# Moving 38 of 48 weight-block subtractions from GpSimd to VectorE in a two-layer metaformer kernel

## The edit

The first ten low parts (those of slots below 0) stay on Pool. The other 38 are made by VectorE, one slot later in its order than they had been in Pool's, and ahead of the mixers' work of the same slot. They count on a semaphore of their own, `lo_late`, for which TensorE and the storing queue wait. To have that semaphore, two others are merged into `zeroed`.

```diff
+    EARLY = sum(1 for slot, _, _, _ in splits if slot < 0)
-        consts, ind_zero, up_zero, up_loaded, up_ready_m = (
-            sem("consts"), sem("ind_zero"), sem("up_zero"), sem("up_loaded"), sem("up_matrix"))
+        consts, zeroed, up_loaded, up_ready_m = (
+            sem("consts"), sem("zeroed"), sem("up_loaded"), sem("up_matrix"))
+        def low_there(eng, r):
+            if r < EARLY:
+                eng.wait_ge(lo_done, r + 1)
+            else:
+                eng.wait_ge(lo_late, r + 1 - EARLY)
# SyncE
-            sp.wait_ge(ind_zero, 1)
+            sp.wait_ge(zeroed, 1)
             def store_parted(r):
-                sp.wait_ge(lo_done, r + 1)
+                low_there(sp, r)
             def first_expert():
-                sp.wait_ge(lo_done, len(splits))
+                low_there(sp, len(splits) - 1)
-            sp.wait_ge(up_zero, 1)
+            sp.wait_ge(zeroed, 2)
# GpSimd
             def low_parts():
-                for r, (slot, q, n, i) in enumerate(splits):
+                for r, (slot, q, n, i) in enumerate(splits[:EARLY]):
# TensorE
             def block_ready(q):
-                    pe.wait_ge(lo_done, split_of[q] + 1)
+                    low_there(pe, split_of[q])
# VectorE
+            def low_parts():
+                for r, (slot, q, n, i) in enumerate(splits[EARLY:], EARLY):
+                    yield slot + PART + 1
+                    v.wait_ge(hi_done, r + 1)
+                    to = ring[:, i % RING, :, :]
+                    v.tensor_tensor(to[:, 1, :], raw[:, i % RING, 1, :], to[:, 0, :].bitcast(f32), ALU.subtract)\
+                        .then_inc(lo_late, 1)
             beside = [Beside(part) for part in (
-                patch(0, 0, FIRST), ...
+                low_parts(), patch(0, 0, FIRST), ...
```

More of the change, by code:

```diff
@@ L338, in metaformer @@
         ring_stored, w0_loaded = ring_of("ring_stored", RING), ring_of("w0_loaded", RING)
-        hi_done, lo_done, used = sem("hi_done"), sem("lo_done"), sem("used")
+        hi_done, lo_done, lo_late, used = sem("hi_done"), sem("lo_done"), sem("lo_late"), sem("used")
         rm_loaded, rm_free, xr_ready, xn_hi, xn_ready = (
@@ L1387, in link @@
                 v.wait_ge(dve, steps[0])
-            v.memset(ind[:, :, :], 0.0).then_inc(ind_zero, 1)
-            v.memset(upS[:, :, :], 0.0).then_inc(up_zero, 1)
+            v.memset(ind[:, :, :], 0.0).then_inc(zeroed, 1)
+            v.memset(upS[:, :, :], 0.0).then_inc(zeroed, 1)
             link(v.memset(half_neg[:, :], -0.5))
@@ L1806, in add_down @@
                 v.tensor_tensor(dst, dst, PS[:, 2 * c:2 * c + 2, 0:FN], ALU.add).then_inc(dn_added, 1)
+            def low_parts():
[5 more added lines that the diff above has]
+                        .then_inc(lo_late, 1)
             beside = [Beside(part) for part in (
-                patch(0, 0, FIRST), mixer(0, 0, FIRST + 29, dense), patch(0, 1, FIRST + 27, 0.7), mixer(0, 1, 6, dense),
+                low_parts(), patch(0, 0, FIRST), mixer(0, 0, FIRST + 29, dense), patch(0, 1, FIRST + 27, 0.7), mixer(0, 1, 6, dense),
                 patch(1, 0, FFN, 0.45), mixer(1, 0, FFN + 13, tight))]
```

## The computation

```python
x = x + conv0(layernorm_channels(x))          # pool to 3x3 tokens, projections, scan, upsample
t = tokens(x)
t = t + ffn0(layernorm(t))                    # 4 experts, token i goes to expert i % 4:
    # gu = x4 @ gate_up[e]; inter = silu(gate) * up; out = inter @ down[e]
x = images(t)
x = x + conv1(layernorm_channels(x))
t = tokens(x)
t = t + ffn1(layernorm(t))                    # 8 experts, top 2 of a router
```

## Where the time went without the edit

| | |
|---|---|
| time, median of 3 | 1192.97 us (1192.59 to 1206.85) |
| profiled execution | 1200.3 us, span 1198.1 us |
| TensorE (PE) busy | 1043.6 us, 87% |
| VectorE (DVE) busy | 739.0 us, 62% |
| ScalarE (ACT) busy | 476.4 us, 40% |
| GpSimd (POOL) busy | 383.6 us, 32% |
| mean granted clock | 0.933 |

### One profiled run, no edit

How to read it: one execution, slowest core, us unless ns; L and a number is a source line. 1 busy time by engine, 2 the same in 40 slices (tenths; PEclk the granted TensorE clock), 3 DMA queues, 4 the chain that set the end, 5 groups by cost and what they waited for, 6 DMA issues and landing times. The chain is left out here.

```text
span 1198.1 us, 18118 instructions
## 1 busy us (share of the span) xinstructions
PE 1043.6 (87%) x5916; PEld 876.2 (73%) x5916; DVE 739.0 (62%) x1411; ACT 476.4 (40%) x987; POOL 383.6 (32%) x302
## 2 busy tenths in 40 slices
PE   6877789678888998789978999798978999999986
PEld 4555688668887697679977768666867888888864
DVE  5776758987848575877685434575558334444327
ACT  3372227422323326315612433742662344443333
POOL 1104515434343203102102333442342443333421
PEclk9976889889989999899989999899998999999995
DMA  8426738656779357455754456463591589996568
GB/s 281 151 67 254 240 108 293 233 196 208 248 267 337 123 189 248 136 184 190 278 202 158 141 195 224 167 241 105 192 322 58 204 318 326 358 341 209 192 247 301
DMA packets 94661, 261.59 MB, mean 218 GB/s; under 512 B 10040, under 2 KB 48408, under 8 KB 78704
## 3 DMA queue, kind: packets, MB, share of 16 engines
q1 hardware_dynamic: 59800, 173.78, 40.7%
q0 software_dynamic: 14624, 48.64, 11.5%
q10 hardware_dynamic: 20152, 38.02, 10.0%
HBM read 168.59 MB, written 91.82 MB: 217 GB/s over the span
## 5 line engine op out<-in xcount | busy, mean ns | idle before, releaser
L652 POOL TENSOR_TENSOR sb_ring<-sb_raw,sb_ring 128x1024 fp32r<-128x1024 f32 x48 | 127.4, 2663 | 233.8 <-ACT sb_ring L1219 205.9
L712 PE MATMUL ps<-sb_xnH,sb_ring 128*128 128x288 f32 x512 | 165.1, 322 | 21.0 <-DVE sb_sg L1795 15.0
L675 POOL DMA_INDIRECT y_dram<-sb_ysb,sb_target x86 | 87.1, 1013 | 241.6 <-ACT sb_ysb L1304 224.4
L1005 PE MATMUL ps<-sb_w,sb_xtH 128*128 x344 | 152.5, 443 | 13.6 <-DVE sb_hh L1847 12.7
L713 PE MATMUL ps<-sb_xnH,sb_ring 128*128 128x288 f32 x512 | 156.6, 306 | 0.0
L714 PE MATMUL ps<-sb_xnL,sb_ring 128*128 128x288 f32 x512 | 156.1, 305 | 0.0
L1840 DVE TENSOR_TENSOR sb_xtL<-ps,sb_xtH 128x512 fp32r<-128x512 f32 x86 | 59.4, 691 | 143.6 <-ACT sb_xtH L1284 143.5
L1007 PE MATMUL ps<-sb_w,sb_xtH 128*128 x344 | 138.2, 402 | 0.0
L1006 PE MATMUL ps<-sb_w,sb_xtL 128*128 x344 | 137.6, 400 | 0.0
L712 PEld LDWEIGHTS ps<-sb_xnH,sb_ring 128*128 128x128 f32 x512 | 101.5, 198 | 27.0 <-DVE sb_sg L1795 16.6
L666 POOL DMA_INDIRECT sb_xs<-xn_dram,sb_source x86 | 87.9, 1022 | 54.2 <-DVE sb_source L1751 28.6
(11 more groups left out here) (246 smaller groups left out, 2325.1 us busy)
## 6 DMA issues: line engine op xcount, KB each, us to landing
w_dram<-sb_ring SPq DMA_DIRECT2D x48, 1024.0 KB, 5.1
sb_w<-w_dram SPq DMA_DIRECT2D x48, 1024.0 KB, 7.2
sb_ring<-w_dram SPq DMA_DIRECT2D x24, 1024.0 KB, 6.4
sb_raw<-in_w_ffn SPq DMA_DIRECT2D x24, 512.0 KB, 5.8
sb_raw<-in_w_ffn SPq DMA_DIRECT2D x48, 256.0 KB, 4.7
sb_X<-in_x SPq DMA_DIRECT2D x16, 576.0 KB, 8.7
sb_g<-y_dram ACTq DMA_DIRECT2D x18, 512.0 KB, 8.2
xn_dram<-sb_XN ACTq DMA_DIRECT2D x14, 512.0 KB, 5.3
```

Of the source, the lines that this page charges most:

```text
L652: pool.tensor_tensor(to[:, 1, :], raw[:, i % RING, 1, :], to[:, 0, :].bitcast(f32), ALU.subtract)\
L675: pool.indirect_dma_start(y_dram[h], bass.IndirectOffsetOnAxis(ap=target[:, h, m:m + 1], axis=0), ysb[:, r, :], None).then_inc(y_stored[r] ...
L712: pe.matmul(out_ap, w[0], xh, start=start, stop=False)
L1005: pe.matmul(PS[:, 1, :], xtH[:, i % 2, k, :], wh, start=k == 0, stop=False)
```

## A guess before measuring

TensorE was taken to set the pace, mostly waiting for VectorE. From 1193 us, 6 us of added waits and 7 us of gain from Pool gave 1192 us, 8 times in 10 between 1178 and 1208 us.

## On the chip

Change in run time: -0.91%.

The changed kernel takes 1184.92 us (median of 8 runs, 1182.29 to 1191.39); the kernel before, run beside it, 1195.07 us. The ratio is 0.9909 with a 95% interval of 0.9884 to 0.9933: 0.9% faster, some 11 us, clear of noise and within 2%. The profiled execution took 1185.06 us; that of the kernel before, 1200.3 us, was some 5 us slower than its median, so differences between the two traces are that much too large.

What follows compares the result with a forecast made beforehand.

Steps and rivals of the forecast that it cites:

- the relief: VectorE's two-SBUF-tile operations speed up once Pool's subtractions go: 0.53 us on each of 12 subtractions, 26 us in all.
- the step from busy time to the path: From 210 to 450 us most of VectorE's net 20 us falls into idle gaps; 6 us lands on TensorE's waits.
- VectorE's added work: 38 subtractions moved from Pool to VectorE at 1.2 us each: 46 us more work.
- The rows of waits: TensorE's waits at the expert layer's matmuls: 31.6 us gate product, 25.2 low hidden part, 9.7 Pool's low weight parts.
- The strongest way to slower: From 210 to 330 us VectorE, 83% full, becomes the bottleneck: 30 us more, 1223 us; slower by over 2% 0.09.
- late low parts: Rival in the follow-up experiments: Pool delivered low weight parts late, delaying the store and next block; no chance given.
- Pool's order: Rival in the follow-up experiments: powers of the norms and scan's products stood behind Pool's subtractions; no chance given.

## Looking back

### Why the prediction was right, and which term was too small

The range held: 1178 to 1208 us forecast, 1184.92 measured, within 2% as expected. The centre, 1192 us, was 7 us high: it had one microsecond of gain where there were 10 to 11. The range held although the relief was sized too small and the step from busy time to the path was wrong in kind; that the centre still came within 7 us was in part luck.

**The main cause.** The kernel became 0.9% faster (ratio 0.9909, 0.9884 to 0.9933) because Pool's 38 wide subtractions no longer stop VectorE's operations on two SBUF tiles. With Pool subtracting again beside the changed kernel at the same places, three short subtractions of constants for each and waited for by nobody, it took 1206.5 us, 1.7% more than with the change. With Pool held busy for 2.96 us at the same 38 places by a power of 14 columns it took 1189.3 us, a loss whose interval overlaps the change's. So it is the wide access to SBUF and not the occupied engine.

**VectorE's added work was sized right.** The prediction took 1.2 us for a 128x1024 subtraction and 46 us for 38; the trace has 1.25 and 47.4 us.

**The relief was the mis-sized term.** The prediction read it off one instruction, a 128x1152 subtraction of 1.35 us at best and 1.88 in the mean, and took 26 us in all; the trace shows 44.6 us. The low hidden part gave back 11.4 us (633 to 454 ns), the scan 6.7 us (2309 to 1738 ns), the shifted and the low normalised rows 6.1 and 5.7 us. The scan was not named in the prediction, though the kernel before shows that 2.3 us is not its own length: its 24 instructions took from 1.33 to 3.53 us with a median of 1.36. (Its row is not a clean measure of these 38 subtractions: with three short ones put back in the place of each it stayed at 1.64 us.) So VectorE's net was +3 us and not +20.

**The step from busy time to the path was wrong.** The prediction took added work and relief as one sum of busy time, 20 us net, and put 6 us of it, three tenths, on TensorE's waits, on the ground that most falls into gaps. Against that it put 7 us of gain, half of a 9.7 us wait for Pool and what hangs on it. The runs show two prices in its place. With VectorE's late subtractions cut to 32 columns (and the low weight parts replaced by the high ones) the kernel took 1167.5 us, ratio 0.9742: 39 us of added work cost 20 us, half of it. From the kernel before to that one, with neither engine's late subtractions, it is 31 us of gain, and most of that is relief, as said below. By the intervals of the ratios both are good to about 5 us. The difference, 11 us, is what was measured for the change. So VectorE's busy time rose by 3 us and the kernel still became faster. Were all of the 31 us relief, each of its 44.6 us would have been worth 0.7 us on the path, against 0.5 for the added work; that difference is an estimate within the spread of the ratios.

**The rows of waits were read at twice their size.** The prediction had TensorE waiting 31.6 us for the gate product, 25.2 for the low hidden part and 9.7 for Pool. Those rows count most stops twice, at the weight load and at the matmul. The matmuls alone waited 15.0, 11.7 and 4.5 us, so half of 9.7 was by chance near the whole of the true wait. That wait was to go; in its place came one of 9.4 us for VectorE's low parts. What fell were the waits for the gate product and the low hidden part, together from 26.7 to 15.2 us. I put that down to relief in short operations that TensorE stands waiting for.

**The strongest way to slower did not come.** Thirty microseconds more were to come from VectorE as the bottleneck between 210 and 330 us. It is busy 99.5 us of 120 there before and 100.9 after: the new subtractions went in and nearly as much holding-up went out, while TensorE got more done in the same stretch (93.8 us busy before, 97.9 after).

**How much of the 31 us is holding-up.** With Pool's true subtractions running beside, but waited for by no arithmetic, and VectorE's cut to 32 columns, the kernel took 1207.1 us, 40 us more than without them. 10 of the 40 are the matmuls' longer waits for the 32-column pieces (2.9 to 12.8 us), which the kernel before has not. The 30 us left are an estimate of the holding-up from above, since the held pieces may have put back other work too. It is about all of the 31 us, but with the spread of the ratios (some 5 us each) it leaves room for several microseconds of late low parts or of Pool's order, which were not measured by themselves. The store and the arithmetic were free of Pool there; the loads into the ring waited for it, at a price that was not measured, though ScalarE waited no longer for raw blocks than without Pool's subtractions (16.0 us against 25.8). A milder company, three short subtractions of constants in place of one, cost 14 us.

The Trainium skill has this rule, SBUF — State Buffer, "SBUF: two separate sides": VectorE and GpSimd share a pair of ports under an exclusive lock; a VectorE operation takes it in a two-port mode, or with two SBUF inputs against a GpSimd operation that reads SBUF, and whichever starts first has it for the whole instruction while the other is blocked. The traces agree for wide GpSimd instructions: one scaling of three columns lasted 1.02 us, to Pool's end; the low hidden part, the scan, the shifted and the low normalised rows, all with two SBUF inputs, became 20 to 28% shorter; rows with a PSUM input and the statistics of one tile (686 ns in both) did not move. They do not agree for the power of 14 columns, and here the measurement decides: it ran for 2.96 us in the mean with its inputs in SBUF, and the low hidden part went only from 454 to 488 ns; one subtraction of two SBUF tiles of 1152 columns began 0.93 us into such a power and took 1.37 us, near its usual 1.35.

### What to carry to other kernels

Before moving work between GpSimd and VectorE, compare median and mean of VectorE's rows with two SBUF inputs while GpSimd streams SBUF (458 and 633 ns for the low hidden part here): most of the difference can come back with the move, and here 44.6 of the added 47.4 us of busy time came back. As I read the waits, it is worth most where the held-up operation is short and another engine stands waiting for it, and busy time alone shows nothing of that. Before adding up waits of TensorE, check whether a row counts one stop twice, at the weight load and at the matmul. The time won is spent on the added work, though: with the work gone from both engines the kernel was 31 us shorter, with it moved from one to the other 11.

### What the runs showed that was not expected

The length of Pool's instruction seems to count as well as its share of the time. Pool's three short subtractions of 342 columns (116 us of Pool's time in all) left the low hidden part at 0.51 us; one of 992 columns (100 us in all) brought it to 0.62 us and single cases of 0.45 us to 2.33. The two also differ in what they read and in the type they write, so the length alone is not proved.
